# Unread matmuls on TensorE in three stages of a fusion block, and a rearranged gate stage

### What does this kernel compute?

```python
h = tok(x)                                   # noisy linears, gate, projection, position
h = jnp.concatenate([h, txt], axis=1)        # (8, 192, 128)
h = h + lstm(layernorm(h))                   # 192 steps, one after the other
h = h + ffn0(layernorm(h))                   # pooled softmax gate, 2 of 8 experts for a whole sequence
h = h + attn(layernorm(h))                   # 8 heads, keeps the 32 largest of each row
h = h + ffn1(layernorm(h))                   # one of 8 experts for each token

def ffn0(x):
    aw = softmax(x @ attn_w + attn_b, axis=1)
    pooled = jnp.sum(x * aw, axis=1)
    gates = softmax(pooled @ gate_w + gate_b)
    _, idx = top_k(gates, 2)
    g = gates * mask(idx); g = g / (sum(g) + 1e-9)
    ...                                      # gelu(gelu(x @ w1 + b1) @ w2 + b2), weighted by g
```

### What does the change do?

In the token block, unread matmuls on zeros (4, 3, and 1 three times) are put between the last variance matmuls and the first input products. In the recurrence, three unread f16 matmuls of 512 columns follow the input product of each step, 576 in all. In the gate stage, POOL adds the first 160 of 192 time steps to the residual during the recurrence, and DVE the last 32 at the stage's start; the scores are negated, so that one VectorE operation for each chunk falls away; the index of the chosen experts is taken from the logits and no longer from the probabilities; the sync engine starts the first experts' four loads in the gate stage's block and no longer in the next; 20 and 9 unread matmuls follow the scores and the logits, and 12 stand ahead of the first expert. The first sequence's weighted sum of the experts and its normalization move from POOL to DVE, where one operation does what two did.

```diff
+T_EARLY = 160
+WARM, FILL = 12, 3
...
+        def add_recurrent(eng, c, lo, hi):
+            o = h_res[:, NLN * c:NLN * (c + 1)].rearrange("p (b t) -> p b t", b=2)[:, :, lo:hi]
+            return eng.tensor_tensor(o, by_t(h_in, c, lo, hi), by_t(hseq, c, lo, hi), ALU.add)
...
+                    def zeros(n, ps=bank[4]):
+                        for _ in range(n):
+                            pe.matmul(ps[:, :], warm[:, 0:P], warm[:, :], start=True, stop=True)
...
+                    pe.wait_ge(s_tnorm, 1)
+                    zeros(4)
                     variance(1)
+                    zeros(3)
...
                     for j in (0, 2, 3, 1):
                         input_part(pe, j, 0, slice(0, GB))
+                        if j != 3:
+                            zeros(1)
...
+                    pool.wait_ge(s_hq, T_EARLY + 1)
+                    for c in range(NCH):
+                        add_recurrent(pool, c, 0, T_EARLY).then_inc(s_early, 1)
...
                             input_part(pe, q, 1 - k, bass.ds(it * (2 * GB) + (1 + k) * GB, GB))
+                            for _ in range(FILL):
+                                pe.matmul(bank[4][:, :], wh[0][:, 0:P], wh[0][:, :], start=True, stop=True)
...
+        def unread(pe, ps, n):
+            for _ in range(n):
+                pe.matmul(ps[:, :], wh[0][:, 0:P], wh[0][:, :], start=True, stop=True)
...
                     sp.dma_start(chosen[0:1, :], topi[:, 0:KSEL]).then_inc(s_idxd, 16)
                     sp.wait_ge(s_idxd, 16)
+                    e = [expert_of(sp, k) for k in range(KSEL)]
+                    for k in range(KSEL):
+                        load_first(sp, e[k], k)
+                    for k in range(KSEL):
+                        load_second(sp, e[k], k)
...
+                    for c in range(NCH):
+                        add_recurrent(dve, c, T_EARLY, T).then_inc(s_res, 1)
...
-                        link(dve.tensor_reduce(smax[:, 2 * c:2 * c + 2],
-                                               bank[4 + c][:, 0:NLN].rearrange("p (b t) -> p b t", b=2), AX_X, ALU.max))
-
-                        link(dve.tensor_scalar(sbias[:, 2 * c:2 * c + 2], smax[:, 2 * c:2 * c + 2],
-                                               col[:, C_AB:C_AB + 1], -1.0, ALU.add, ALU.mult))
-                        dve.tensor_scalar(sbias[:, 2 * c:2 * c + 2], sbias[:, 2 * c:2 * c + 2],
-                                          col[:, C_AB:C_AB + 1], None, ALU.add).then_inc(s_sb, 1)
+                        link(dve.tensor_reduce(smin[:, 2 * c:2 * c + 2],
+                                               bank[4 + c][:, 0:NLN].rearrange("p (b t) -> p b t", b=2), AX_X, ALU.min))
+
+                        dve.tensor_scalar(sbias[:, 2 * c:2 * c + 2], smin[:, 2 * c:2 * c + 2],
+                                          col[:, C_AB:C_AB + 1], col[:, C_AB:C_AB + 1], ALU.subtract, ALU.add)\
+                           .then_inc(s_sb, 1)
...
-                    link(dve.tensor_reduce(lmax[:, :], lg[:, :], AX_X, ALU.max))
-                    dve.tensor_scalar(lmax[:, :], lmax[:, :], -1.0, None, ALU.mult).then_inc(s_lm, 1)
+                    link(dve.max(ltop[:, :], lg[:, :]))
+                    dve.max_index(topi[:, :], ltop[:, :], lg[:, :]).then_inc(s_idx, 1)
+                    dve.tensor_scalar(lmax[:, :], ltop[:, 0:1], -1.0, None, ALU.mult).then_inc(s_lm, 1)
...
-                    dve.max_index(topi[:, :], top[:, :], lp[:, :]).then_inc(s_idx, 1)
...
+                    unread(pe, bank[2], 20)
                     pe.wait_ge(s_pool, 1)
...
+                    unread(pe, bank[2], 9)
                     pe.wait_ge(s_dg, 1)
...
                 def _(pe):
+                    unread(pe, v_ps, 12)
                     pe.wait_ge(s_wat, 32)
...
+                    def first_combine(k):
+                        dve.wait_ge(c_eo, k + 1)
+                        if k:
+                            dve.wait_ge(p_h2, 1)
+                        dve.scalar_tensor_tensor(h_res2[:, cols(0)], eo[:, k, :], gates[:, k:k + 1],
+                                                 (h_res2 if k else h_res)[:, cols(0)], ALU.mult, ALU.add)\
+                           .then_inc(p_h2, 1)
+
+                    first_combine(0)
+                    first_combine(1)
+                    dve.wait_ge(c_rstd, 1)
+                    dve.tensor_tensor(xn[:, :], xc[:, :], rstd[:, :], ALU.mult).then_inc(p_xn, 1)
...
-                    combine(0, 0)
-                    combine(0, 1)
-                    norm(0)
```

More of the change, by code:

```diff
@@ L62 @@
 (C_W1B, C_W1SB, C_W2B, C_W2SB, C_W3B, C_AW, C_AB) = range(7)
-WARM = 12
+T_EARLY = 160
+WARM, FILL = 12, 3
 NCOL = 7
@@ L116, in build, with by_t @@
         h16 = sb("h16", [P, B, 5], F16)
+        h_res = sb("h_res", [P, N])
+        NCH = N // NLN
+        def by_t(a, c, lo, hi):
+            return a[:, 0:N].rearrange("p (t b) -> p b t", b=B)[:, 2 * c:2 * c + 2, lo:hi]
+        def add_recurrent(eng, c, lo, hi):
+            o = h_res[:, NLN * c:NLN * (c + 1)].rearrange("p (b t) -> p b t", b=2)[:, :, lo:hi]
+            return eng.tensor_tensor(o, by_t(h_in, c, lo, hi), by_t(hseq, c, lo, hi), ALU.add)
         ig_ps, f_ps, o_ps = [bank[0], bank[1]], [bank[6], bank[3]], [bank[7], bank[5]]
@@ L172, in build @@
             s_img, s_pool, s_col = (tsem(n) for n in ("s_img", "s_pool", "s_col"))
-            s_norm, s_wi = tsem("s_norm"), tsem("s_wi")
+            s_norm, s_wi, s_tnorm = tsem("s_norm"), tsem("s_wi"), tsem("s_tnorm")
             s_braw, s_bsplit, s_brow = tsem("s_braw"), tsem("s_bsplit"), tsem("s_brow")
@@ L381, in text_norm @@
                         dve.wait_ge(t_std, i + 1)
-                        dve.tensor_tensor(text(xn_in, i), tcen_ps[i][:, :], rstd[:, 1 + i, :], ALU.mult)
+                        dve.tensor_tensor(text(xn_in, i), tcen_ps[i][:, :], rstd[:, 1 + i, :], ALU.mult)\
+                           .then_inc(s_tnorm, 1)
                     clip(0)
@@ L425, in text_variance @@
                         pe.matmul(tvar_ps[i][:, :], average, sq[:, 1 + i, :], start=True, stop=True).then_inc(t_var, 1)
+                    def zeros(n, ps=bank[4]):
+                        for _ in range(n):
+                            pe.matmul(ps[:, :], warm[:, 0:P], warm[:, :], start=True, stop=True)
                     pe.wait_ge(s_warm, 1)
-                    for _ in range(WARM):
-                        pe.matmul(bank[7][:, :], warm[:, 0:P], warm[:, :], start=True, stop=True)
+                    zeros(WARM, bank[7])
                     pe.wait_ge(s_x, 16)
@@ L481, in build @@
             blank = lb("blank", [P, NBLK, XR])
-            s_blank = sem("s_blank")
+            s_blank, s_early = sem("s_blank"), sem("s_early")
             with nc.Block() as block:
@@ L591, in _ @@
                             input_part(pe, q, 1 - k, bass.ds(it * (2 * GB) + (1 + k) * GB, GB))
-        h_res = sb("h_res", [P, N])
+                            for _ in range(FILL):
+                                pe.matmul(bank[4][:, :], wh[0][:, 0:P], wh[0][:, :], start=True, stop=True)
         xn_b = sb("xn_b", [P, N])
@@ L597, in build, with expert_of, load_first, load_second @@
         chosen = sb("chosen", [1, B * KSEL], U32)
-        NCH = N // NLN
+        ew = sb("ew", [P, KSEL, XW])
+        s_ewd, s_ewo = [sem("a_ew0"), sem("a_ew1")], [sem("a_ewo0"), sem("a_ewo1")]
+        def expert_of(sp, i):
+            return sp.value_load(chosen[0:1, i:i + 1] if isinstance(i, int) else chosen[0:1, bass.ds(i, 1)],
+                                 min_val=0, max_val=NE - 1)
+        def unread(pe, ps, n):
+            for _ in range(n):
+                pe.matmul(ps[:, :], wh[0][:, 0:P], wh[0][:, :], start=True, stop=True)
+        def load_first(sp, e, k):
+            sp.dma_start(ew[:, k, 0:W1W], expert0[bass.ds(e, 1), :, 0:W1W].rearrange("e p w -> (e p) w"))\
+              .then_inc(s_ewd[k], 16)
+        def load_second(sp, e, k):
+            sp.dma_start(ew[:, k, W1W:XW], expert0[bass.ds(e, 1), :, W1W:XW].rearrange("e p w -> (e p) w"))\
+              .then_inc(s_ewo[k], 16)
         with ExitStack() as gst:
@@ L612, in build @@
             gbias = gb("gbias", [B, NE])
-            smax = gb("smax", [P, B])
+            smin = gb("smin", [P, B])
             sbias = gb("sbias", [P, B])
@@ L620, in build @@
             lmax = gb("lmax", [B, 1])
+            ltop = gb("ltop", [B, 8])
             le = gb("le", [B, NE])
@@ L669, in _ @@
                         act.activation(esc[:, b, :], bank[4 + b // 2][:, T * (b % 2):T * (b % 2 + 1)], ACT.Exp,
-                                       bias=sbias[:, b:b + 1], accum_out=esum[:, b:b + 1]).then_inc(s_es, 1)
+                                       scale=-1.0, bias=sbias[:, b:b + 1], accum_out=esum[:, b:b + 1]).then_inc(s_es, 1)
                     act.wait_ge(s_lm, 1)
@@ L683, in link @@
                         dve.wait_ge(s_ch, n)
-                    def by_t(a, c):
```

(28 more changed lines are left out.)

### Where does the old version spend its time?

One profiled execution on the slowest core, in us unless ns is written; L12 is line 12 of the kernel. 1 busy time (PEld: TensorE's weight loads), 2 busy tenths in 40 slices (PEclk: granted clock), 3 DMA queues, 4 the chain that ended last, 5 costly groups with the idle time before them and its releaser, 6 DMA issues. The chain is left out here.

```text
span 736.2 us, 17536 instructions
## 1 busy us (share of the span) xinstructions
PE 518.0 (70%) x4737; PEld 411.2 (56%) x4738; DVE 467.2 (63%) x2396; ACT 378.4 (51%) x1627; POOL 181.5 (25%) x353
## 2 busy tenths in 40 slices
PE   8667666766666676673586788788868786550796
PEld 4555555555555555551445656666656564440796
DVE  5455555555555555556068778979899999922342
ACT  6555545555554555545336646656575655420463
POOL 4200000000000000000106345453645553516143
PEclk9555555555555555557658857766797865655799
DMA  4740000000000000000301101010110000002231
GB/s 151 266 130 0 0 0 0 0 0 0 0 0 0 0 0 0 0 0 0 115 1 59 56 3 59 1 59 1 59 43 18 0 2 1 1 1 86 72 91 44
DMA packets 14624, 24.31 MB, mean 33 GB/s; under 512 B 3392, under 2 KB 8640, under 8 KB 14448
## 3 DMA queue, kind: packets, MB, share of 16 engines
q1 hardware_dynamic: 12976, 20.95, 9.1%
q0 software_dynamic: 1184, 2.83, 1.1%
q10 hardware_dynamic: 416, 0.01, 0.0%
HBM read 18.45 MB, written 5.32 MB: 32 GB/s over the span
## 5 line engine op out<-in xcount | busy, mean ns | idle before, releaser
L581 PE MATMUL bank<-h,wh 128*128 128x8 f16 x2304 | 92.6, 171 | 93.0 <-DVE h L540 92.4
L581 PEld LDWEIGHTS bank<-h,wh 128*128 128x128 f16 x2304 | 76.0, 104 | 113.1 <-DVE h L540 112.4
L129 PE MATMUL bank<-xn_in,wi 128*128 (+1 forms) x392 | 119.6, 399 | 0.7 <-DVE xn_in L377 0.7
L554 ACT ACTIVATE sig_ig<-bank 128x16 f32<-128x16 f32 x192 | 35.1, 183 | 133.2 <-PE bank L581 133.2
L531 DVE SCALAR_TENSOR_TENSOR cell<-sig_ig 128x8 f32<-128x8 f32 x192 | 32.5, 169 | 111.0 <-ACT sig_ig L554 111.0
L129 PEld LDWEIGHTS bank<-xn_in,wi 128*128 128x128 f32 x392 | 98.0, 310 | 1.1 <-issue 1.0
L1251 DVE MATCH_REPLACE8 rest<-m,rest 128x192 f32<-128x192 f32 x288 | 95.6, 341 | 0.0
L1246 DVE MAX8 m<-rest 128x8 f32<-128x192 f32 x288 | 83.5, 345 | 0.0
L647 POOL MEMSET ones<- 8x128 f32 x1 | 0.2, 195 | 296.6 <-POOLq L484 296.6
L1301 POOL TENSOR_TENSOR prob<-keep,ex 128x192 f32<-128x192 f32 x96 | 55.4, 590 | 25.5 <-DVE keep L1263 20.9
L540 DVE TENSOR_TENSOR_SCAN h<-mul,add 128x40 f16<-128x40 f32 x192 | 46.5, 242 | 17.0
(11 more groups left out here) (240 smaller groups left out, 1086.9 us busy)
## 6 DMA issues: line engine op xcount, KB each, us to landing
ew<-expert SPq DMA_DIRECT2D x16, 258.0 KB, 2.8
xw<-expert SPq DMA_DIRECT2D x1, 4112.0 KB, 13.9
ew<-expert SPq DMA_DIRECT2D x16, 256.5 KB, 3.5
scr_x<-blank SPq DMA_DIRECT2D x1, 2441.5 KB, 20.3
xs<-scr_x SPq DMA_DIRECT2D x19, 128.5 KB, 2.1
tw<-tokw SPq DMA_DIRECT2D x1, 512.0 KB, 3.7
x_sb<-xT SPq DMA_DIRECT2D x1, 512.0 KB, 5.5
h_in<-txtT SPq DMA_DIRECT2D x1, 512.0 KB, 6.7
```

Of the source, the lines that this page charges most:

```text
L129: pe.matmul(o, wi[:, j * P:(j + 1) * P], xn_in[:, cols], start=(j != 2), stop=False, skip_group_check=True)
L581: mm = pe.matmul(gate_out(j, k, q * B, (q + 1) * B), wh[w][:, j * P:(j + 1) * P], h16[:, :, part], start=False, stop=False, skip_group_che ...
```

### How long did it take before?

| what | value |
|---|---|
| median of three runs | 736.16 us (732.63 to 737.50) |
| the profiled execution's own time | 738.14 us |
| its span | 736.2 us |
| busy in the span: PE, DVE, ACT, POOL | 518.0, 467.2, 378.4, 181.5 us |
| mean granted clock of PE | 0.641 |
| one step of the recurrence (starts of L581 at 201.10 and 202.67) | 1.57 us |
| in one step: 12 matmuls L581 from 201.10, L129 from 201.44, L131 from 201.99 to 202.19 | 1.09 us in all |
| POOL from the last ACT result of the first experts (362.25) to h_res2 (364.11) | 1.86 us |
| granted clock from 400 to 665 us, DVE's busy share there | 0.72, 87% |

### Did it help?

Change in run time: +3.4%.

The changed kernel took 770.41 us, the median of four runs (759.33, 764.62, 776.20, 776.72), against 736.26 us before. The ratio is 1.0341 with a 95% interval of 1.0286 to 1.0396: slower. The ratio rests on the two shorter runs, whose mean granted clock was 0.809 and 0.804; that of the two longer ones was 0.781, and with them the kernel is slower still.

The account below looks back on a forecast made before the run. The prediction took the recurrence as a closed loop of 192 steps, about 300 us, with TensorE's share at half clock. From 736 us it took 17 for the recurrence and 9 for gate stage and first expert: 710 us, range 697 to 723.

Parts of the forecast that it names:

- Three fills a step close PE's gaps, so that 1.00 is kept: Recurrence: three unread matmuls a step fill TensorE's pauses for the gates, so full clock replaces the 0.50 granted there.
- If the clock stays at 0.50, a step needs about 2.3 us: Recurrence: at half clock three unread matmuls take 1.3 us, a step about 2.3 instead of 1.57 us; total about 870.
- the chance of slower: Whole kernel: 0.06 for slower by over 1%, beside 0.90 for faster by over 1% and 0.04 for within 1%.
- the rival: Recurrence: clock stays at 0.50 in spite of the unread matmuls, about 870 us; slower by over 1% had chance 0.06.
- Full clock gives 0.09 us a step, 17 us in all: Recurrence: of 0.37 us from first matmul to first sigmoid, full clock saves 0.09; about 17 us in all, bounds 5 to 27.
- The three unread matmuls fit, with 1.45 us of PE's work in a step: Recurrence at full clock: unread matmuls 0.66, own matmuls 0.34, input product about 0.45; 1.45 us in an expected 1.47 us step.
- The gate stage gives 9 us.: Gate stage and first expert: earlier start, fewer operations, earlier loads, full clock and DVE's combine and normalization together save 9 us.
- 6.7 us were forecast: Gate stage: ScalarE's start 3.5 us sooner, one operation less per chunk 1, index from logits 1.2, earlier loads 1.
- in the first expert 3.5 were forecast: First expert: its 5.14 us shrink by about 2 at full clock; DVE's combine and normalization give 1.5.
- at most 1 us was taken off: Ahead of the first expert: up to 1 us lost where the 12 unread matmuls outlast the load.
- The token block's zeros cost a few tenths: Token block: the unread matmuls on zeros cost a few tenths of a us.
- The attention keeps its time: Attention behind the gate stage and experts: bound by DVE, its time unchanged.

### Why was the prediction wrong?

The prediction was 710 us, and the kernel took 770.41 us. The main cause: with half clock granted to TensorE, a step of the recurrence with the three unread matmuls takes 2.30 us instead of 1.57 us, and in the one profiled run (759.33 us) half clock was granted for 89 of the recurrence's 330 us. That gives 27 us, where the span grew by 21.3. With the unread matmuls of the recurrence taken out, and all else of the change kept, the kernel took 742.98 us beside 739.42 for the kernel before (ratio 1.0024, interval 0.9977 to 1.0070).

- "Three fills a step close PE's gaps, so that 1.00 is kept." This is the step that failed. The gaps were closed: PE was busy without a pause from 21.7 to 75.7 us. The clock was at 1.00 when the recurrence began, fell at about 24.4 us in the midst of this, and stayed at 0.50 for 51 us. It rose to 1.00 at 75.7 us and was at 0.50 again from 290.7 to 328.2 us. Executions of the same kernel differ by 17 us, longer with a lower mean clock. With two unread matmuls a step PE was busy for 348 of 350 us at 0.50 and the clock never rose: 794.69 us. I had taken PE's busy share in the token block, where 1.00 was granted, as the sign of what gives a full clock. Other windows of the kernel before already spoke against that, with PE busy for 62% at 1.00 and for 88% at 0.54 (time, PE busy and its instructions, granted clock, DMA share, GB/s):

```profile
16.00:20.00 4.00, 2.49 (x14) 1.00 0.00 0
...
382.00:386.00 4.00, 3.51 (x12) 0.54 0.00 0
```

The Trainium skill ("TensorE: Matmul & The Clock Gate", section "What's actually happening") says that the throttled state is the default and that activity releases it. The trace agrees that 0.50 can be left with PE busy (at 75.7 us), but being busy in the profile was not enough for it in the 350 us of the kernel with two.

- "If the clock stays at 0.50, a step needs about 2.3 us": right as a mechanism and to the number (2.30), but the chance of slower was put at 0.06, and the rival stood there only in its extreme form, half clock for all 192 steps. What came was a mixture, some 37 steps at 2.30 us, +27 us.
- "Full clock gives 0.09 us a step, 17 us in all": a size that was wrong by a factor of over four. At full clock a step took 1.55 us, 0.02 less than at half. The 12 matmuls of 8 columns took 0.46 us together instead of 0.48. With the same three matmuls put alone into the kernel before, one execution had full clock from 34.6 us to the end of the recurrence, and the recurrence still ended 0.4 us later than before. There was little to win: full clock in all 192 steps would give about 4 us (192 x 0.02), and with the 5.2 us of the gate stage (below) less the 3.2 us that POOL's additions took, the time would be near 730 us, by this estimate, and not 710. So the unread matmuls carried a large price for a small prize.
- "The three unread matmuls fit, with 1.45 us of PE's work in a step": right at full clock, where the step kept its length. At half clock PE has 1.02 us of its own and 0.427 us for each fill, and the fills (these unread matmuls) stand ahead of the next step's matmuls in PE's queue. One fits (1.45 us) and cost nothing: 740.78 us, ratio 1.0015 (0.9969 to 1.0060). Two make 1.87 us and three 2.30.
- POOL's additions in the recurrence had no price in the prediction, only their gain in the gate stage. For 5.1 us of POOL's work VectorE's two-input operations took up to 1.28 us instead of 0.15, and the loop lost 3.2 us in two steps, with the unread matmuls in the recurrence and without them. With the three unread matmuls a step they cost more: PE stood idle for 2.5 us, the clock fell, and 37 us at half clock followed. With the additions moved to VectorE that stretch was gone, and the kernel took 752.06 us. The Trainium skill ("SBUF — State Buffer", section "SBUF: two separate sides") says that VectorE and GpSimd share a pair of ports under an exclusive lock, for a VectorE operation with two SBUF inputs among others. The trace agrees: the reciprocal with its one input kept its 0.18 us in the midst of it.
- "The gate stage gives 9 us." It gave 5.2. Up to the issue of the expert's load 6.7 us were forecast, and 6.4 came (20.83 us after the recurrence instead of 27.26); in the first expert 3.5 were forecast, and 3.2 came (7.1 us instead of 10.3). The term that was mis-sized is that of the 12 unread matmuls, for which at most 1 us was taken off. They ran at half clock, after a pause of PE of 3.0 us, took 5.03 us, and the expert began 7.3 us after its load was issued instead of 2.85: 4.4 us lost. In the kernel without the recurrence's unread matmuls, taking these 12 out as well let the expert begin 2.83 us after the issue and not 6.67.
- "The token block's zeros cost a few tenths": the recurrence began at 21.73 us, where it had begun at 21.74, so they cost nothing.
- "The attention keeps its time": 372.1 and 370.7 us from the first sequence's h_res2 to the end, as forecast.

Open is why the clock fell at 24.4 us with PE busy, why 0.50 was kept so long, why it ended at 34.6, 75.7 or 87 us in three profiles with three unread matmuls a step, and why it never ended in the one with two. No run here looks at it, and none takes out alone the unread matmuls of the token block or the other 29 of the gate stage.

### What carries over to other kernels?

Work that is meant to lift a clock has to fit into the gap at the low clock too: price it at the level that you have, not at the one that you hope for. Ahead of that, ask what the full clock would be worth, from the path and not from the engine's busy time; here 12 short matmuls gave 0.02 us. And an addition on GpSimd is not free beside a loop on VectorE, even if GpSimd has nothing else to do.

### What did the runs show of the hardware?

- A busy PE in the profile is no proof of a full clock: 348 of 350 us busy with 0.50 granted.
- The time does not grow with the number of unread matmuls: 740.78 us with one a step, 794.69 with two, 770.41 with three.
- Twelve f16 matmuls of 8 columns with their weight loads took 0.48 us at 0.50 and 0.46 at 1.00, while a matmul of 512 columns took 0.43 and 0.22 us from start to start.
- One idle stretch of 2.5 us in a loop almost without pauses went with a fall of the clock, and 37 us passed until it was up again.
- The windows over the kernel's first 7 us list 1.00, though the 12 unread matmuls of 512 columns there took 5.30 us, 0.44 us each, as such a matmul takes at 0.50 elsewhere (0.43); the granted clock listed for the start is not to be relied on.
